# Building the collecting matrix of a mixture of experts already turned, from 128 rows spread through memory

### Which function is being tuned?

```python
pos = cumsum(one_hot) * one_hot - 1            # place of the token in its expert's buffer
buf.at[ei, pos].add(xr)                        # dispatch, cap = 19 places per expert and batch
h = einsum('eti,eih->eth', einp2, w_c_fc) + b_c_fc
g = einsum('eti,eih->eth', einp2, w_gate) + b_gate
o = einsum('eth,eho->eto', silu(h * g), w_c_proj) + b_c_proj
sel = eo[i, p]                                 # collect; p past the last place is clamped to it
out = sum(pr[..., None] * sel, axis=1)
x = x + tanh(g_ffn) * out
```

### What was edited?

The places and the weights (128 tokens x 2 x 8 experts x 8 pairs) are written into one 128 x 128 tile, the place as the partition that it will have, turned by one transpose in step 3, and stored to memory. Twenty transfers read it back, each repeating one expert's row of 1024 values on 19 partitions (45 for the last expert's). GpSimd compares with the partition's own number and multiplies by the weights. The sixteen transposes, their four copies and the two comparisons of VectorE go. The rounded weights of the last experts move to memory of their own, and the four new tiles take the attention's.

```diff
             # sync engine
+            sp.wait_ge(rT_ready, 1)
+            sp.dma_start(spread.rearrange("k e n t -> (k e n) t"), readsT[:, :]).then_inc(st_reads, 16)
+            sp.wait_ge(st_reads, 16)
+            for k, (first, last) in enumerate(((slotT0, slotT1), (pwT0, pwT1))):
+                for e in range(E0):
+                    sp.dma_start(first[e * CAP:(e + 1) * CAP, :, :],
+                                 spread[k, e].unsqueeze(0).broadcast_to([CAP, NP, P])).then_inc(ld_reads, 16)
+                for a in range(2):
+                    for e in range(E0, E):
+                        at = GAP * a + (e - E0) * CAP
+                        rows = CAP if e < E - 1 else GAP - (E - 1 - E0) * CAP
+                        sp.dma_start(last[at:at + rows, :, :],
+                                     spread[k, e].unsqueeze(0).broadcast_to([rows, NP, P])).then_inc(ld_reads, 16)
             # gpsimd
-            g.memset(coll[:, :, W0:].rearrange("p n (a s) -> p n a s", a=2)[:, :, :, W1:], 0.0).then_inc(gap_zero, 1)
+            for lo, hi in ((0, E0), (E0, E)):
+                g.iota(place_of[:, lo:hi], [[CAP, hi - lo]], base=-1, channel_multiplier=0,
+                       allow_small_or_imprecise_dtypes=True).then_inc(c_rows, 1)
+            g.iota(row0[:, :], [[0, 1]], base=0, channel_multiplier=1,
+                   allow_small_or_imprecise_dtypes=True).then_inc(c_rows, 1)
...
-            def weigh(i):
...
-                then(g.tensor_tensor(again, cv[:, :, E0:E, :], pv[:, :, E0:E, :], ALU.mult))
-                g.tensor_tensor(cv, cv, pv, ALU.mult).then_inc(coll_ready, 1)
...
             for u in range(done, E):
                 remainder(u)
-            for i in range(4):
-                weigh(i)
             for u in range(E, 2 * E):
                 remainder(u)
+
+            pool.wait_ge(ld_reads, 16 * 2 * (E0 + 2 * (E - E0)))
+            for i, (turned, at, by, rows) in enumerate(((collT0, slotT0, pwT0, row0[0:W0, :]),
+                                                        (collT1, slotT1, pwT1, row1[:, :]))):
+                g.tensor_scalar(turned[:, :, :], at[:, :, :], rows, None, ALU.is_equal).then_inc(coll_eq, 1)
+                pool.wait_ge(coll_eq, i + 1)
+                g.tensor_tensor(turned[:, :, :], turned[:, :, :], by[:, :, :], ALU.mult).then_inc(collT_ready, 1)
             # tensor engine
-            def turn_coll(i):
...
+            def turn_reads():
+                pe.wait_ge(reads_ready, 2)
+                nc.tensor.transpose(pT2[:, 512:512 + P], reads[:, :, :, :].rearrange("p k e n -> p (k e n)"),
+                                    ident[:, :]).then_inc(rT_ps, 1)
...
-                pe.wait_ge(collT_ready, 4)
+                pe.wait_ge(collT_ready, 2)
...
-                if m in TURN_COLL_AT:
-                    turn_coll(TURN_COLL_AT.index(m))
+                if m == READS_AT:
+                    turn_reads()
             # scalar engine
+                if m == READS_AT + 1:
+                    act.wait_ge(rT_ps, 1)
+                    sc.activation(readsT[:, :], pT2[:, 512:512 + P], ACT.Copy).then_inc(rT_ready, 1)
             # vector engine
-            def coll_out(i):
...
-                v.tensor_scalar(slotc[:, :, :], slot[:, :, :], float(CAP), None, ALU.min).then_inc(dve_chain, 1)
...
-                then(v.tensor_tensor(pw[:, :, :], pw0[:, :, :], pw1[:, :, :], ALU.add))
-
-            def reads_of(h):
...
+                own = reads[:, :, :, :].rearrange("p k e n -> p k n e")
+                dve.wait_ge(c_rows, 2)
+                v.scalar_tensor_tensor(out=own[:, 0], in0=slot[:, :, :], scalar=float(CAP),
+                                       in1=place_of[:, :].unsqueeze(1).broadcast_to([P, NP, E]),
+                                       op0=ALU.min, op1=ALU.add).then_inc(reads_ready, 1)
+                v.tensor_tensor(own[:, 1], pw0[:, :, :], pw1[:, :, :], ALU.add).then_inc(reads_ready, 1)
```

More of the change, by code:

```diff
@@ L97, in gated_attention_moe @@
         w_hi_first = sb("w_hi_first", [128, E // 2, 2, F], F32R)
+        w_hi_last = sb("w_hi_last", [128, E // 2, 2, F], F32R)
         with nc.sbuf_tensor("w_raw", [128, E, 2, F], F32) as w_raw:
@@ L128, in gated_attention_moe @@
         oT1 = sb("oT1", [C, B, GAP])
-        coll = sb("coll", [P, NP, W0 + 2 * GAP])
+        place_of = sb("place_of", [P, E])
+        row0 = sb("row0", [P, 1])
+        row1 = sb("row1", [P, 1])
+        reads = sb("reads", [P, 2, E, NP])
+        readsT = sb("readsT", [P, P])
         xn2 = xn
@@ L140, in gated_attention_moe @@
         slot = sb("slot", [P, NP, E])
-        slotc = sb("slotc", [P, NP, E])
         dl = sb("dl", [P, NP])
@@ L147, in gated_attention_moe @@
         pw1 = sb("pw1", [P, NP, E])
-        pw = sb("pw", [P, NP, E])
         with ExitStack() as attention:
@@ L168, in gated_attention_moe @@
         collT1 = sb("collT1", [P, NP, P])
+        slotT0 = sb("slotT0", [W0, NP, P])
+        slotT1 = sb("slotT1", [P, NP, P])
+        pwT0 = sb("pwT0", [W0, NP, P])
+        pwT1 = sb("pwT1", [P, NP, P])
         osl0 = sb("osl0", [W0, B, C])
@@ L171, in gated_attention_moe @@
         hs = sb("hs", [128, 2, ES])
-        w_hi_last = sb("w_hi_last", [128, E // 2, 2, F], F32R)
         oT0 = sb("oT0", [C, B, W0])
@@ L289, in gated_attention_moe @@
         disp_ready = sem("disp_ready")
-        slot_ready = sem("slot_ready")
-        coll_ready = sem("coll_ready")
+        reads_ready = sem("reads_ready")
+        st_reads = sem("st_reads")
+        ld_reads = sem("ld_reads")
+        c_rows = sem("c_rows")
+        coll_eq = sem("coll_eq")
         xe_ps = sem("xe_ps")
@@ L298, in gated_attention_moe @@
         oT_ready = sem("oT_ready")
-        cT2_ps = sem("cT2_ps")
+        rT_ps = sem("rT_ps")
+        rT_ready = sem("rT_ready")
         collT_ready = sem("collT_ready")
@@ L309, in gated_attention_moe @@
         out_v = out.rearrange("(n a) i c -> (a i) n c", a=2)
+        spread = nc.dram_tensor("spread", (2, E, NP, P), F32).ap()
         XH = NP // 2
@@ L313, in gated_attention_moe @@
         POOL_UNITS = [0, 1, 2, 3, 4, 4, 4, 4]
-        TURN_COLL_AT = [13, 14, 15, 16]
+        READS_AT = 3
         TURN_OUT_AT = [26, 27, 28, 29]
@@ L414, in _ @@
                    allow_small_or_imprecise_dtypes=True).then_inc(c_route, 1)
-            g.memset(coll[:, :, W0:].rearrange("p n (a s) -> p n a s", a=2)[:, :, :, W1:], 0.0).then_inc(gap_zero, 1)
+            for lo, hi in ((0, E0), (E0, E)):
[3 more added lines that the diff above has]
+                   allow_small_or_imprecise_dtypes=True).then_inc(c_rows, 1)
+            for a in range(2):
+                pool.wait_ge(c_rows, 3 + a)
+                g.iota(row1[GAP * a:GAP * a + GAP, :], [[0, 1]], base=0, channel_multiplier=1,
+                       allow_small_or_imprecise_dtypes=True).then_inc(c_rows, 1)
+            pool.wait_ge(c_rows, 5)
             g.memset(oT1[:, :, W1:], 0.0).then_inc(gap_zero, 1)
@@ L771, in down @@
                     last.then_inc(f_ps, 1)
-            def turn_coll(i):
[L775 to L791, removed]
+            def turn_reads():
+                pe.wait_ge(reads_ready, 2)
+                nc.tensor.transpose(pT2[:, 512:512 + P], reads[:, :, :, :].rearrange("p k e n -> p (k e n)"),
+                                    ident[:, :]).then_inc(rT_ps, 1)
             def turn_out(i):
-                pe.wait_ge(collT_ready, 4)
+                pe.wait_ge(collT_ready, 2)
+                pe.wait_ge(gap_zero, 1)
+                pe.wait_ge(rT_ready, 1)
                 if 1 <= i < 5:
@@ L1259, in weights @@
                                     ).then_inc(dve_chain, 1)
-                v.tensor_scalar(slotc[:, :, :], slot[:, :, :], float(CAP), None, ALU.min).then_inc(dve_chain, 1)
-                n[0] += 3
+                n[0] += 2
                 dve.wait_ge(dve_chain, n[0])
-                then(v.tensor_tensor(pw[:, :, :], pw0[:, :, :], pw1[:, :, :], ALU.add))
-            def reads_of(h):
[L1268 to L1272, removed]
+                own = reads[:, :, :, :].rearrange("p k e n -> p k n e")
[4 more added lines that the diff above has]
+                v.tensor_tensor(own[:, 1], pw0[:, :, :], pw1[:, :, :], ALU.add).then_inc(reads_ready, 1)
             M = E * FC
@@ L1278, in _ @@
                     weights()
[L1279 to L1282, removed]
                 if m in TURN_OUT_AT:
```

### What does the profiler show before the change?

The page is one execution under the profiler, slowest core; times in us unless marked ns, Lnnn a source line. Parts: engine busy times, 40 slices in busy tenths (PEclk is TensorE's granted clock), DMA queues, the critical chain, the costliest instruction groups (busy, mean ns, idle before and its releaser), DMA issues.

```text
span 133.1 us, 3214 instructions
## 1 busy us (share of the span) xinstructions
PE 112.4 (84%) x1247; PEld 89.0 (67%) x1247; DVE 83.8 (63%) x217; ACT 75.4 (57%) x163; POOL 55.6 (42%) x81
## 2 busy tenths in 40 slices
PE   5876697797797885895989999999999999999680
PEld 5664364565564664774977788988988898777260
DVE  0489999389999999588834683435653435453142
ACT  0524449964675694983196657756465756442510
POOL 7289780800445764933568059998000000000000
PEclk9999869999999999999599999999999999999998
DMA  2942999992000000000000000000000000000005
GB/s 70 306 70 89 361 349 350 347 348 60 5 0 5 5 5 0 5 0 0 5 2 0 0 0 0 5 0 0 0 0 0 5 0 2 0 0 0 0 5 158
DMA packets 12061, 8.52 MB, mean 64 GB/s; under 512 B 2239, under 2 KB 9998, under 8 KB 12046
## 3 DMA queue, kind: packets, MB, share of 16 engines
q1 hardware_dynamic: 10694, 7.59, 18.8%
q10 hardware_dynamic: 1352, 0.73, 2.0%
HBM read 7.78 MB, written 0.52 MB: 62 GB/s over the span
## 4 chain that ended last, share of the span: by engine, by line
PE 57%; DVE 19%; ACT 12%; issue 4%; DMA 4%; POOL 1%; SPq 0%; DVEq 0%; ACTq 0%
PE pT L769 13%; PE pS L741 7%; PE pS L743 7%; PE pS L742 6%; DVE pm L1100 5%; DVE negmax L1097 4%; PE pT L483 4%; DMA x_sb<-in_x_dram 4%; ACT kbd L882 3%; DVE rden L1106 3%; ACT xe L977 2%; ACT pm L912 2%; ACT vbd L899 2%; PE p L816 2%; PE pT L565 2%
## 5 line engine op out<-in xcount | busy, mean ns | idle before, releaser
L1229 DVE SCALAR_TENSOR_TENSOR hg<-pS,bT,hs 128x304 f32<-128x304 f32 x32 | 17.1, 534 | 25.2 <-ACT hs L999 25.2
L999 ACT ACTIVATE hs<-pS,bT 128x304 f32<-128x304 f32 x32 | 16.5, 515 | 21.8 <-PE pS L743 21.4
L769 PE MATMUL pT<-z,wp_sb 128*128 128x304 f32 x64 | 22.1, 428 | 1.0 <-ACT z L1005 0.4
L742 PE MATMUL pS<-xe,w_lo 128*128 128x304 f32 x64 | 19.3, 302 | 0.0
L1005 ACT ACTIVATE z<-hg 128x304 f32<-128x304 f32 x32 | 14.3, 448 | 0.3 <-DVE hg L1229 0.3
L912 ACT ACTIVATE pm<-pm 128x1024 f32<-128x1024 f32 x8 | 8.5, 1057 | 8.0 <-DVE pm L1100 8.0
L742 PEld LDWEIGHTS pS<-xe,w_lo 128*128 128x128 f32 x64 | 12.1, 189 | 1.3
L741 PE MATMUL pS<-xe,w_hi_first 128*128 128x304 f32 x32 | 12.4, 388 | 0.4 <-DVE hg L1229 0.3
L741 PE MATMUL pS<-xe,w_hi_last 128*128 128x304 f32 x32 | 12.3, 385 | 0.0
L769 PEld LDWEIGHTS pT<-z,wp_sb 128*128 128x128 f32 x64 | 10.3, 188 | 3.0 <-issue 1.6
L1097 DVE TENSOR_REDUCE negmax<-pS 128x8 f32<-128x512 f32 x16 | 10.9, 682 | 2.0 <-PE pS L543 2.0
(11 more groups left out here) (193 smaller groups left out, 257.2 us busy)
## 6 DMA issues: line engine op xcount, KB each, us to landing
w_raw<-in_L_ffn_w_c_fc_dram SPq DMA_DIRECT2D x8, 256.0 KB, 6.4
w_raw<-in_L_ffn_w_gate_dram SPq DMA_DIRECT2D x8, 256.0 KB, 6.2
wp_sb<-in_L_ffn_w_c_proj_dram SPq DMA_DIRECT2D x8, 256.0 KB, 7.4
x_sb<-in_x_dram SPq DMA_DIRECT2D x2, 256.0 KB, 4.7
c_sb<-in_ctx_dram ACTq DMA_DIRECT2D x2, 256.0 KB, 5.2
out_dram<-c_sb SPq DMA_DIRECT2D x1, 256.0 KB, 2.4
out_dram<-c_sb SPq DMA_DIRECT2D x2, 128.0 KB, 2.2
wkv_sb<-in_L_xattn_Wkv_dram ACTq DMA_DIRECT2D x1, 128.0 KB, 5.8
```

What stands on the lines that cost most here:

```text
L742: mm(out, lhs_lo, rhs_hi, start=False, stop=False)
L769: last = mm(pT2[:, 0:ES], wp_sb[:, e, c, :], z[:, m % 3, :], start=(c == 0), stop=(c == FC - 1))
L999: sc.activation(hs[:, m % 2, :], pS[m % 2][:, 0:ES], ACT.Identity, bias=bfc_sb[:, e, c:c + 1]).then_inc(h_ready, 1)
L1229: v.scalar_tensor_tensor(out=hg[:, m % 2, :], in0=pS[m % 2][:, 512:512 + ES], scalar=bg_sb[:, e, c:c + 1], in1=hs[:, m % 2, :], op0=ALU.ad ...
```

### How fast was the old version?

| | us |
|---|---|
| median of 3 runs | 135.44 (134.04 to 138.1) |
| profiled execution, its own time | 134.88 |
| its span in the profile | 133.1 |
| TensorE busy | 112.4 (84%) |
| VectorE busy | 83.8 (63%) |
| ScalarE busy | 75.4 (57%) |
| GpSimd busy | 55.6 (42%) |

### What was predicted before the run?

TensorE was taken to set the time from 73 to 125 us; -1.77 for sixteen transposes, +0.11 for one new one and -0.2 for two VectorE comparisons gave about -1.9 us, so 133.5 us, range 131.9 to 135.7.

### Did it help?

The kernel now needs 31.6% more time.

The kernel took 178.46 us (median of 10 runs, 176.27 to 182.02) against 137.43 us before (median of 10, 134.04 to 139.87): a ratio of 1.316, 95% interval 1.306 to 1.327. The profiled execution took 177.5 us, its span 175.8 us.

What follows compares the result with a forecast made beforehand.

Steps and rivals of the forecast that it cites:

- 256 KB takes 6.4 us to land among others at about 350 GB/s, so by 93 us: Twenty loads repeating the stored places and weights, 1.98 MB, were to have landed by 93 us.
- The other side: Badly spread loads, slower GpSimd comparisons: matrix ready near 115 us, TensorE waits some 5, 138.5 us; slower by over 2%: 0.13.
- turned, copied and on their way by about 80: Places and weights, ready near 77 us, were to be transposed, copied and start towards memory by about 80 us.
- the stretch is bound by TensorE: From 73 to 125 us TensorE sets the time; work leaving its queue saves time unless something it awaits comes late.
- the 1.9 forecast: Total saving: -1.77 us for transposes, +0.11 for one new transpose, -0.2 for VectorE's comparisons.
- The sixteen transposes were put at 1.77 us: Four behind each of steps 13 to 16: five steps take 8.52 us, of which 6.75 are their own.
- the 0.2 us put down for VectorE's two comparisons: Removing two 0.78 us comparisons, the first at 77.11 us, between products TensorE needs two steps later, saves 0.2 us.
- the latest time forecast was 107.5: Matrix ready at 107.5 us, likely 105, before the first turn of expert outputs at some 110.0; slack 2.5 to 5.
- The store: Writing the turned places and weights to memory, begun by about 80 us, was to take some 3 us.
- the 14.4 put down at most: GpSimd's two products of 2.36 us and two comparisons at a pessimistic 4.8 us each, after the loads.

### Why was the prediction wrong?

The prediction was 133.5 us with a range of 131.9 to 135.7; the kernel took 178.46 us. The main cause is that sixteen of the twenty loads, those of 19 rows, each ran on one DMA engine, all on the same one, so that TensorE waited 33.9 us for the collecting matrix. With the 19-row loads cut into 16 and 3 rows, and nothing else changed, the kernel took 141.65 us, 36.8 of the 41.0 us back.

- The step that failed: "256 KB takes 6.4 us to land among others at about 350 GB/s, so by 93 us". This priced the loads at the rate of transfers that fill 128 partitions. The loads of 19 rows moved at 26 GB/s with a DMA share of 0.06, one engine of sixteen, and queued behind each other, so the last landed at 141.81 us, 54 us after the first was issued. The same transfers in number and bytes took 174.75 us of kernel time when cut into 17 and 2 rows and 141.95 us when cut into 18 and 1, so what the count divides by decides. The Trainium skill, page "DMA: Bandwidth & Descriptors", section "Why a DMA increments its semaphore by 16 and not by 1", says that a transfer is dealt to the largest number of engines up to sixteen that divides the size of the slowest dimension on both of its sides. The runs agree: by that rule 19 and 17 rows get one engine, 18 nine, 16 sixteen, and 45 fifteen; 17 and 19 were slow, 16 and 18 fast, and the rate rose to 66 GB/s in a 4 us stretch that held a 45-row load, and to 389 GB/s over 0.2 us.
- The other side was seen as a mechanism and mis-sized: loads of few rows that "spread badly over the DMA engines" were given as the way to 138.5 us. The first turn of the expert outputs then waits 33.9 us, not some 5. The estimate had no rate for a transfer on one engine; 78 KB at 350/16 = 22 GB/s would have given 3.6 us each, 57 us for sixteen one behind another, from rows of the profile before alone.
- A second step failed: "turned, copied and on their way by about 80". The store began at 85.85 us. The change took away the point where GpSimd waited for VectorE, so eight of its remainders, 1.24 us each, ran beside VectorE's small operations on the weights: adding one to 128x8 values took 1.07 us in place of 0.16, four such operations lost 0.8 to 1.1 us each, and TensorE waited 3.0 us for the places. The operations also began 1.9 us later than before, with the granted clock at 0.50 until 74 us in that run. With GpSimd held until the places were written, and the slow loads kept, the operations had their old durations and the kernel took 172.47 us, 6.0 less by the medians; with the loads mended as well the store began at 79.75 us, the forecast 80. The Trainium skill, page "SBUF — State Buffer", section "SBUF: two separate sides", says that GpSimd and VectorE share a pair of ports as an exclusive lock, and that a VectorE operation with two inputs in SBUF, or in a two-port mode, waits out a GpSimd instruction that began before it. The trace agrees for the two kinds of two-input operation that it can tell: the product of two small tiles took 0.96 us instead of 0.17, and the gating product, with one input in PSUM, kept its 0.53. The reciprocal, with one input, kept its 0.20 us; the addition has one input too and was slowed, and no run shows in which mode it ran.
- TensorE's clock added to it. After the 3.0 us wait the granted clock was 0.50 from 84 to 88 us, the 1.2 GHz level, and steps took up to 2.5 us instead of 1.35, three of them 2.3 us more in all; with GpSimd held and that wait gone it was 1.00 there. After the 33.9 us wait it was 0.50 again at 150 to 154 us.
- Right in kind, wrong in size: the stretch is bound by TensorE, and what leaves its queue leaves the time. With both faults mended the stretch up to the first turn took 1.4 us less, of the 1.9 forecast. The sixteen transposes were put at 1.77 us, and the five steps that held them became 1.43 shorter, as every fourth step has a pause of about 0.35 us that the transposes had covered; the 0.2 us put down for VectorE's two comparisons came to no more than 0.1. In the times even the 1.4 is not resolved: 135.72 us against 137.46 (ratio 0.998, interval 0.983 to 1.013).
- Right partly by luck: in that mended kernel the matrix was ready at 108.05 us, 2.6 us before its use, where the latest time forecast was 107.5. The terms were off both ways. The store took 1.6 us and not 3, the loads, even spread wide, 16.1 us and not 10, and GpSimd's comparisons and products 10.7 us and not the 14.4 put down at most (2.87 and 2.34 us each in the changed kernel).

### What carries over to other kernels?

Price a transfer by its own row count and not by the rate of the big loads: look at the number of rows, ask how many of sixteen engines it can fill, and where it is 17 or 19, cut it (19 rows cut into 16 and 3 gave 36.8 us here). Loads that fill one engine do not run side by side: here they all stood in line for the same one. When a change removes a wait, ask what the freed engine will now run beside. A saving of 1.8 us read from a full queue came out as 1.4 in one trace and cannot be told in the times, too little to justify a chain with 2.6 us of slack.

### What did the runs show of the hardware that was not expected?

- The granularity of the row count: the same bytes in the same number of transfers, 36, took 174.75 us of kernel time with the 19 rows cut at 17 and 141.95 us cut at 18.
- A wide load overtakes narrow ones: a 45-row load issued last moved at up to 266 GB/s near 129 us, while loads of 19 rows issued before it went on at 26 GB/s until 141.81 us.
- A queue behind one slow engine holds back its issuer: the issues of the fourteen later loads had medians of 2.9 us in each of their three groups, against 0.29 us for the first six. With the loads cut into 16 and 3 rows 36 issues took 13.3 us, and in the kernel with both faults mended the loads moved 177 GB/s in the fullest of the five 4 us stretches from 80 to 100 us, half of the weight loads' 350.
- GpSimd's comparison with a number per partition took 2.87 us for 114x1024 values, less per value than a pass over 128 values per partition had suggested (0.60 us, so 4.8 for 1024).
